# A graph network on one core: waits for older events placed ahead of the newest landing in the gather loops, and a lookup table in bf16

**Profiler page.** The page is one execution under the profiler, slowest core; times in us unless marked ns, Lnnn a source line. Parts: engine busy times, 40 slices in busy tenths (PEclk is TensorE's granted clock), DMA queues, the critical chain, the costliest instruction groups (busy, mean ns, idle before and its releaser), DMA issues. The chain is left out here.

```text
span 7370.2 us, 103466 instructions
## 1 busy us (share of the span) xinstructions
PE 3474.0 (47%) x21149; PEld 2739.6 (37%) x21150; DVE 3804.0 (52%) x8853; ACT 1977.3 (27%) x5226; POOL 3629.7 (49%) x3965
## 2 busy tenths in 40 slices
PE   3466665663555555535788822243232234232332
PEld 1355655551444444424444412232232233222232
DVE  5555555556555555557677779822232222232333
ACT  1345444441555455533344410110000001000001
POOL 1455555541555555511566502246666654666664
PEclk8777777786666666667899965576566557666655
DMA  3444444443333333311211100021111112111111
GB/s 118 125 142 143 143 140 135 141 123 111 104 101 103 102 103 102 103 64 34 61 55 55 50 5 0 7 96 43 44 43 44 44 50 90 42 44 44 44 44 49
DMA packets 371162, 569.61 MB, mean 77 GB/s; under 512 B 86858, under 2 KB 247772, under 8 KB 370524
## 3 DMA queue, kind: packets, MB, share of 16 engines
q0 software_dynamic: 140272, 311.94, 14.7%
q1 hardware_dynamic: 230764, 256.45, 10.6%
HBM read 509.24 MB, written 58.86 MB: 77 GB/s over the span
## 5 line engine op out<-in xcount | busy, mean ns | idle before, releaser
L682 POOL DMA_INDIRECT ring<-kv_table,idx x1568 | 1496.7, 955 | 1235.5 <-issue 817.8
L1992 POOL DMA_INDIRECT rows_in<-rel_table,idx x1568 | 1486.7, 948 | 845.4 <-issue 477.7
L1192 PE MATMUL ps_s<-rows_in,onehot 128*128 x3520 | 722.5, 391 | 1674.9 <-SPq L2008 1445.3
L1192 PEld LDWEIGHTS ps_s<-rows_in,onehot 128*128 128x128 f32 x3520 | 675.9, 295 | 1721.5 <-issue 1720.1
L1219 DVE TENSOR_TENSOR acc<-acc,ps_s 128x128 f32 x880 | 251.3, 286 | 1507.8 <-PE ps_s L1192 1488.9
L811 PE MATMUL ps_s<-pv,lent 128*128 128x136 f32 x3520 | 821.0, 387 | 109.6 <-DVE acc L870 109.3
L811 PEld LDWEIGHTS ps_s<-pv,lent 128*128 128x128 f32 x3520 | 705.5, 280 | 148.0 <-DVE acc L870 136.1
L887 DVE TENSOR_TENSOR key<-ps_q,key 128x528 f32<-128x528 f32 x440 | 305.7, 707 | 802.8 <-ACT pv L767 561.8
L1201 DVE TENSOR_SCALAR onehot<-iota_row,dloc_e,ewn_e 128x128 f32<-128x128 f32 x1772 | 544.2, 357 | 191.2 <-issue 151.3
L1720 PE MATMUL ps_f<-s_table,at_lo 128*128 128x392 f32 x1408 | 565.7, 549 | 97.2 <-DVE found L1777 89.5
L766 ACT COPY key<-ring 128x256 f32 x880 | 352.9, 401 | 938.9 <-POOLq L676 566.4
(11 more groups left out here) (316 smaller groups left out, 4692.2 us busy)
## 6 DMA issues: line engine op xcount, KB each, us to landing
dl_row<-dloc_slots SPq DMA_DIRECT2D x132, 640.0 KB, 3.8
eb<-in_edge_attr SPq DMA_DIRECT2D x440, 128.0 KB
ring<-kv_table,idx POOLq DMA_INDIRECT x1568
rows_in<-rel_table,idx POOLq DMA_INDIRECT x1568
flags<-flag_rows SPq DMA_DIRECT2D x88, 168.0 KB
rel_table<-y_out SPq DMA_DIRECT2D x14, 1024.0 KB, 4.3
lo_row<-lo_rows SPq DMA_DIRECT2D x44, 256.0 KB, 4.1
rel_table<-y_out SPq DMA_DIRECT2D x14, 768.0 KB, 3.5
```

The costliest lines, as they stand in the source:

```text
L682: pool.indirect_dma_start(ring3[:, s % (2 * RING), :], None, kv_table, bass.IndirectOffsetOnAxis(ap=idx[:, s:s + 1], axis=0))\
L1192: last_mm = pe.matmul(to, one(n, j), ring_rows(places[m], j), start=(j == 0), stop=(j == 1))
L1992: pool.indirect_dma_start(rows3[:, t, :], None, table, bass.IndirectOffsetOnAxis(ap=idx[:, t:t + 1], axis=0))\
```

**Timings so far.**

| what | value |
|---|---|
| runs of the kernel before, median of 3 | 7359.98 us (7355.11 to 7368.92) |
| the profiled execution, its own time | 7371.93 us |
| its span in the profile | 7370.2 us |
| busy TensorE / VectorE / GpSimd / ScalarE | 3474.0 / 3804.0 / 3629.7 / 1977.3 us |
| mean granted clock of TensorE | 0.683 |

**Reference program.**

```
# block 0: two transformer convolutions, 4 heads of 32
alpha = (q[dst] * (k[src] + e)).sum(per head) / sqrt(32)
w     = softmax of alpha over the edges of one dst
out   = segment_sum(w * (v[src] + e), dst) + x @ Ws + bs
# block 1: MLP on [x, segment_sum(edge_attr, dst)]
# block 2: attention over 16 relations
score = S_src[src, etype] + S_dst[dst, etype] + s_rel[etype]
alpha = softmax of score over the edges of one (dst, etype)
...
# block 3: two weighted relational convolutions, 4 relations
m   = edge_weight * (x[src] @ W[edge_type])
out = segment_sum(m, dst) + x @ root + bias
```

**Modification.**

1. `conv_stream`: at a group's start the order is now: index copy and register load (at a lap's start), wait for the ring place, wait for `last_landed`, wait for the index copy (at a lap's start), and the wait for `landed` last, directly ahead of the first DMA. `pairs_in` is incremented after that DMA is issued. The groups are the same, four each.
2. `relation_scores`: at a group's start `last_landed` is waited for first and `landed` last; the wait for the index copy stands between them. The wait for all landings at a part's start is gone; what the copy takes out of `from_src` is, as before, of the part ahead of the one just issued.
3. `rgcn_sums`: the same order as in 2.
4. `s_table` (fp32) becomes `s_split`, three bf16 parts; a fourth step of the group on VectorE splits `s_out`, ScalarE lays the parts out, `at_lo` is bf16, and a lookup is six bf16 products (three parts that accumulate, two halves) where it was two fp32 products.

```diff
-                            for s in range(OF_ROUND):
-                                turn, place = divmod(s, GROUP)
-                                if place == 0:
-                                    if turn % RELEASES == 0:
...
-                                        pool.wait_ge(idx_ready.sem, idx_ready.at(lap + 1))
...
-                                    if again or turn > 0:
-                                        pool.wait_ge(landed.sem, landed.at(i * (16 * HEADS_C) + turn * (16 * (GROUP - 1))))
-                                        if again or turn > 1:
-                                            pool.sem_inc(issuing.sem, 1)
-                                            pool.wait_ge(last_landed[turn % 2].sem, last_landed[turn % 2].at(i * (8 * TAILS_C) + 16 * (turn // 2)))
-                                            pool.sem_inc(pairs_in.sem, 2)
...
-                                    if lasts is not None:
-                                        wait_for_step(pool, released, taken, lasts[turn % RELEASES * 2 + 1] + 1)
...
+                            for turn, end in enumerate(borders):
...
+                                if at == 0:
+                                    pool.tensor_copy(idx[:, first:first + 2 * RING], idx_all[:, bass.ds(lap * (2 * RING), 2 * RING)])\
+                                        .then_inc(idx_ready.sem, 1)
+                                    reuses = again or first > 0
+                                    if reuses:
+                                        _, lasts = nc.values_load_multi_w_load_instructions(
...
+                                if reuses:
+                                    wait_for_step(pool, released, taken, lasts[(at + end - first - 1) // 2] + 1)
+                                    pool.sem_inc(issuing.sem, 1)
+                                if again or turn > 1:
+                                    pool.wait_ge(last_landed[turn % 2].sem, last_landed[turn % 2].at(i * (8 * TAILS_C) + 16 * (turn // 2)))
+                                    pool.sem_inc(issuing.sem, 1)
+                                if at == 0:
+                                    pool.wait_ge(idx_ready.sem, idx_ready.at(lap + 1))
+                                    pool.sem_inc(issuing.sem, 1)
+                                if follows:
+                                    pool.wait_ge(landed.sem, landed.at(i * (16 * HEADS_C) + 16 * (first - turn)))
+                                    pool.sem_inc(issuing.sem, 1)
+                                for s in range(first, end):
+                                    pool.indirect_dma_start(
...
+                                    if s == first and follows:
...
+                                        pool.sem_inc(pairs_in.sem, known - ahead)
...
                 def group(dve, g, link):
                     split3(dve, link, d_out, rest, parts)
                     link(dve.tensor_copy(xnm[:, bass.ds(g * (G * 2 * R16), G * 2 * R16)], nm_out[:, :]))
-                    link(dve.tensor_copy(s_table[:, bass.ds(g * (G * R16), G * R16)], s_out[:, :]))
+                    split3(dve, link, s_out, s_rest, s_parts)
...
-                at_lo = sb(done, "at_lo", [P, 2 * U * P])
+                at_lo = sb(done, "at_lo", [P, 2 * U * P], BF16)
...
                                 if again:
-                                    pool.wait_ge(landed.sem, landed.at(part * (16 * HEADS_T)))
-                                    for sig in last_landed:
-                                        pool.sem_inc(issuing.sem, 1)
-                                        pool.wait_ge(sig.sem, sig.at(part * (8 * TAILS_T)))
-                                    pool.sem_inc(issuing.sem, 1)
                                     pool.tensor_copy(src_scores[:, bass.ds((part - 2) * CT, CT)], from_src[:, places])\
                                         .then_inc(idx_ready.sem, 1)
...
                                     for half in range(2):
-                                        last_mm = pe.matmul(ps_f[:, b * 1024 + half * 512:b * 1024 + half * 512 + COLS // 2],
-                                                            at_lo4[:, k, u, :], s_table[:, half * (COLS // 2):(half + 1) * (COLS // 2)],
-                                                            start=True, stop=True)
+                                        for part in range(3):
+                                            at = part * COLS + half * (COLS // 2)
+                                            last_mm = pe.matmul(ps_f[:, b * 1024 + half * 512:b * 1024 + half * 512 + COLS // 2],
+                                                                at_lo4[:, k, u, :], s_split[:, at:at + COLS // 2],
+                                                                start=(part == 0), stop=(part == 2))
```

More of the change, by code:

```diff
@@ L1 @@
 from contextlib import ExitStack
+from itertools import accumulate
 import concourse.bass as bass
@@ L31 @@
 GROUP = 4
-RELEASES = 7
+STREAM_GROUPS = (4,) * 7
 LAPS = -(-NTP // RP)
@@ L36 @@
 ROUNDS = TILES // (4 * RING)
-assert ROUNDS * 4 * RING == TILES and RING > CP + 2 and 4 * RING % (2 * GROUP) == 0
+assert ROUNDS * 4 * RING == TILES and RING > CP + 2 and sum(STREAM_GROUPS) == 2 * RING
 assert RP % RC == 0 and RP >= NW - 1 + RC and RP * LAPS > NTP and STEPS < NPAIR * 2 * CP + 1
@@ L609, in conv_stream @@
                 OF_ROUND = 4 * RING
-                HEADS_C, TAILS_C = OF_ROUND - OF_ROUND // GROUP, OF_ROUND // GROUP
+                borders = list(accumulate(2 * STREAM_GROUPS))
+                HEADS_C, TAILS_C = OF_ROUND - len(borders), len(borders)
+                pairs_by = [(end - 1) // 2 for end in borders]
                 ring3 = ring[:, :].rearrange("p (t c) -> p t c", c=KVW)
@@ new lines, in once @@
+                            for turn, end in enumerate(borders):
+                                first = borders[turn - 1] if turn else 0
+                                lap, at = 2 * i + first // (2 * RING), first % (2 * RING)
+                                follows = again or turn > 0
+                                if at == 0:
[4 more added lines that the diff above has]
+                                        _, lasts = nc.values_load_multi_w_load_instructions(
+                                            last_of[0:1, bass.ds((lap - 1) * RING, RING)], engines=(mybir.EngineType.Pool,),
+                                            min_val=0, max_val=NCH * CP - 1, skip_runtime_bounds_check_because=IN_RANGE)
+                                if reuses:
[12 more added lines that the diff above has]
+                                    pool.indirect_dma_start(
+                                        ring3[:, s % (2 * RING), :], None, kv_table,
+                                        bass.IndirectOffsetOnAxis(ap=idx[:, s:s + 1], axis=0))\
+                                        .then_inc((last_landed[turn % 2] if s == end - 1 else landed).sem, 16)
+                                    if s == first and follows:
+                                        ahead = pairs_by[turn - 2] if turn > 1 else pairs_by[turn - 2] - OF_ROUND // 2 if again else 0
+                                        known = pairs_by[turn - 1] if turn else pairs_by[-1] - OF_ROUND // 2
+                                        pool.sem_inc(pairs_in.sem, known - ahead)
@@ L1570, in stores, with relation_scores @@
                              grouped(s_out)[:, lo:hi, :])]
-                project(x, wrel, 4 * R16, lambda sp, sig: None, 0, stores, window, group, 6, keep=keep)
-        def relation_scores(dsplit, score, src_t, typed, src16_tiles, et16_e, pick, s_table):
+                project(x, wrel, 4 * R16, lambda sp, sig: None, 0, stores, window, group, 9, keep=keep)
+        def relation_scores(dsplit, score, src_t, typed, src16_tiles, et16_e, pick, s_split):
             done = ExitStack()
```

55 lines of the change are left out of this document (21 added, 34 removed).

**Forecast.** GpSimd's gather chain was taken to bound four of five gather stages, the lookup the scores. Terms -102 - 108 - 46 - 75 + 3 = -328 gave 7044 us by the profiled execution, 7031 against the median; range 6980 to 7140.

**Outcome.** The edit saved 3.5% of the run time.

The changed kernel takes 7106.16 us, median of four runs (7099.43 to 7108.0), against 7363.03 for the kernel before (four runs); the ratio is 0.965 with a 95% interval of 0.9633 to 0.9667. The forecast was 7031 us in a range of 6980 to 7140: the direction and the range hold, and of the 328 us of the sum some 257 came.

A forecast was written before the change was run, and what follows sets the result against it.

The forecast's parts named there:

- Ordinary borders: Conv streams, 168 group borders not at a lap's start: each loses 0.3 us, 50 us a stream, bounds 34 to 67.
- Lap borders: Conv streams, 27 borders at a lap's start: copy and load hidden, gain 51.5 us in stream 1, 58 in stream 2.
- rival of the unhidden load: Conv lap borders: GpSimd's register load doesn't hide, each gains only 0.3 us, kernel at 7125 us; chance 0.17.
- RGCN streams: Two RGCN streams: 0.12 us less at each of 195 borders, -46 us in all, bounds -39 to -59.
- Scores: Scores stage: the bf16 table takes a chunk from 17.2 to 15.4 us, -75 us, ends -100 and +100.
- rival of half clock all through: Scores lookups: the clock stays low or returns late, +100 us and not -75, kernel at 7207 us; chance 0.12.
- The gathers' earlier end: Scores stage: gathers end 38 us earlier, near 4184, worth nothing alone since the lookup ends the stage.
- The projection: Projection for the scores: three more VectorE operations and a dearer split for each of 7 groups, +3 us.
- The compute as the bound: Stream 1: ScalarE's takes come late in bursts, half of the gain lost, kernel at 7082 us; chance 0.05.
- forecast 165 us: Stream 1: ScalarE's wait for GpSimd's announcement shrinks from 265 to some 165 us.

The follow-up runs named there:

- e3_load_behind: Changed kernel with the register load and ring-place wait at a lap's start put back behind the newest landing; 7211.4 us (ratio 0.979).
- e1_order_only: Changed kernel with the old fp32 table put back and the new order of waits kept; 7155.3 us (ratio 0.9716).
- e8_part_wait: Changed kernel with the old wait for all landings put back at the start of each part of the scores' gathers; 7099.3 us (ratio 0.9638).
- e9_busy_gap: Changed kernel with 12 extra bf16 products into an unused PSUM bank after each chunk's second lookup; ratio 0.9637 to the kernel before.
- the first cut: Kernel before and changed kernel, each with conv streams' `dl_row` loads cut to 128 of 2560 columns after the first chunk; ratios 0.994 and 0.9579.
- both cut: Kernel before and changed kernel, each with conv streams' `dl_row`, `flags` and edge-row loads cut after the first chunk; ratios 0.9857 and 0.9478.

**Why the prediction was right, and where it was too large.**

- **Ordinary borders.** The step "168 x 0.3 = 50 us in each stream" was mis-sized: 168 x 0.216 = 36 and 168 x 0.135 = 23. The mechanism and the 0.3 hold for a border that meets no other transfer, as the medians show, and one step's price of 0.08 us was measured alone. The term failed because I took the mean idle of 2.17 and 1.93 us as one cost that all borders share. It is two: a quick border, and one that lands 1.2 to 1.7 us late, most of them under SyncE's loads. The excess over the median, summed over the borders above it, rose from 74 to 85 us in stream 1 and from 39 to 63 in stream 2; 50 - 11 and 48 - 24 are 39 and 24, the measured gain but for 3 and 1 us.

  That sum is only bookkeeping; the traces tell more. In the time from 1 us ahead of the start of a group's last gather to 1.6 us behind it, SyncE's queue starts packets of over 50 KB at 76 ordinary borders of stream 1, before and after, and at 32 and then 37 of stream 2; all late borders but one are among these. The others went from 2.56 to 2.29 us and from 2.58 to 2.29, the 0.3 of the forecast; those that meet a load from 3.60 to 3.45 and from 3.73 to 3.96. So hardly more borders meet a load: those that do gained half as much in stream 1, and lost in stream 2.

  That the loads cause the late landings is shown; why a border that meets one lands later than before in stream 2 isn't. That the old lap borders, idle for 3 to 5 us anyway, used to cover some of the loads is possible: in `e3_load_behind`, where they are long again, stream 2 has 28 late borders, 48 us over the median, and not 36 with 62 (32 to 38 with 61 to 63 in `e1_order_only`, `e8_part_wait` and `e9_busy_gap`, with the same loop). That is about half of the rise; stream 1 with its 63 late borders shows nothing of it.
- **Lap borders.** 27 x 1.83 = 49 us and 27 x 2.04 = 55, against 51.5 and 58. The rival of the unhidden load is out.
- **Inside groups** the gathers of stream 1 got 6 us longer in all, stream 2 2 us, which had no term. With the two lines above this is 79.5 and 75.4 us in place of 102 and 108.
- **RGCN streams.** 24.9 + 23.0 = 48 us, forecast 46; by the mechanism too: the median border lost 0.11 and 0.10 us, and 0.16 at a chunk's start.
- **Scores.** 69 us from first gather to last lookup, forecast 75. A chunk takes 15.7 us and not 15.4: a pair of lookups at full clock takes 2.7 us and not 2.5 (2.15 and a wait of 0.5 to 0.7 us for VectorE's pick, and not 0.2), and one product in five runs at half clock, where one in eight did before. `e9_busy_gap` prices the clock: from a fifth at half clock to 7% is 17 us, 0.4 a chunk. The rival of half clock all through is out, though it had a point. By the Trainium skill (TensorE: Matmul & The Clock Gate, "A second HAM failure mode: psum-queue depth-cycling") the clock goes up and down in a bf16 loop of products of 512 columns that cycles through PSUM banks; the trace of the lookups, with 392 columns, agrees, with a granted clock of 0.89 and products of 329 and of 535 ns.
- **The gathers' earlier end** was priced at nothing by itself, and `e8_part_wait` shows that its last 28 us are worth nothing here.
- **The projection** cost 5 us (forecast 3).
- **The compute as the bound** was not met by the change, but nearly: waits for a ring place appear in stream 1 as soon as the borders become fewer or the loads thinner. ScalarE's wait for the announcement fell further than the forecast 165 us (from 265.2 in the earlier trace rows):

```profile
ACT key L770 <- POOLq L689: 135.9, 46, 16.1
```

The terms together (us): 79.5 + 75.4 + 48 + 69 - 5 = 267 of the 266 us by the spans.

**What to carry to other kernels.**

In a queue that is served in order, put last the one wait that ends last, and everything that has long been true, register loads above all, ahead of it; each step left behind it costs its own length at every border (0.08 us here). When the border is a landing, price it as two kinds, those that meet another queue's transfers and those that don't, from the distribution of the gaps and not from their mean: a saving in the quick kind can be given back in part by the slow kind. And once waits are in order, the next gain is fewer of them: larger groups brought the ratio from 0.965 to 0.922, more than the change itself, until in one stream the waits for a ring place took part of it.

**What the runs showed of the hardware that was not expected.**

- A register load of GpSimd's sequencer of 1.3 to 3.2 us runs beside gathers that its engine is still working on (the long ones end 0.1 to 0.9 us behind the last of them); moved behind the landing, the same load cost 1.6 to 3.4 us a lap.
- One semaphore step of GpSimd's sequencer costs 0.08 us at the median border in either stream.
- The loads of 640 and 168 KB on SyncE's queue make the landing of gathers of 128 KB (128 rows of 256 numbers) late, by 1.4 to 1.7 us in the mean of the late ones in stream 2 (33.5 us over 24 borders before, 61.6 over 36 after). With the first cut, 11 and 28 late ones are left (before and after the change); with both cut, 3 and 12.
- Up to eight gathers under way at once, in place of five, cost little at the median border: 2.38 and 2.32 us with groups of 7, against 2.34 and 2.30.
